# Factorization machine over 20,000 binary features: three matmuls of 17 columns in place of one of 51, and a last stage on ScalarE and VectorE

## The edit

Each product of a mask block with 51 columns becomes three products with 17 columns each, which add into the same 17 PSUM columns. ScalarE squares the 16 embedding columns of each slice of groups out of PSUM (scaled by the root of one half) and copies the linear column; VectorE's three steps of the last stage become one sum. One activation ahead of the loop loads ScalarE's table.

```diff
-            for n, (g0, g1) in ((0, (0, 4)), (2, (4, GROUPS))):
-                dve.wait_ge(s_acc, n + 1)
-                nc.vector.tensor_reduce(sums[:, g0:g1, :], parts[:, g0:g1, :, :], AX_X,
-                                        ALU.add).then_inc(s_fin, 1)
-            dve.wait_ge(s_fin, 2)
-            ev = sums[:, :, 0:DIM]
-            nc.vector.scalar_tensor_tensor(ev, ev, 0.5, ev, ALU.mult, ALU.mult).then_inc(s_fin, 1)
-            dve.wait_ge(s_fin, 3)
+            dve.wait_ge(s_copied, 1 + 2 * len(SLICES))
             nc.vector.tensor_reduce(y[:, :], sums[:, :, :], AX_X, ALU.add).then_inc(s_y, 1)
+
+        def scalar_program(act):
+            square = mybir.ActivationFunctionType.Square
+            act.wait_ge(s_ones, 1)
+            nc.scalar.activation(table_in, ones[0:1, 0:1], square).then_inc(s_copied, 1)
+            for n, (g0, g1) in enumerate(SLICES):
+                act.wait_ge(s_acc, n + 1)
+                nc.scalar.activation(sums[:, g0:g1, 0:DIM], acc[:, g0:g1, 0:DIM], square,
+                                     scale=math.sqrt(0.5)).then_inc(s_copied, 1)
+                nc.scalar.copy(sums[:, g0:g1, DIM:COLS], acc[:, g0:g1, DIM:COLS]).then_inc(s_copied, 1)
...
                 for j in range(g0, g1):
-                    last = nc.tensor.matmul(acc[:, j, 0:PARTS * COLS], mask[:, j * P:(j + 1) * P], w,
-                                            start=False, stop=stop)
+                    for part in range(PARTS):
+                        last = nc.tensor.matmul(acc[:, j, 0:COLS], mask[:, j * P:(j + 1) * P], w(part),
+                                                start=False, stop=stop and part == PARTS - 1)
                 return last
...
             for j in range(GROUPS):
-                nc.tensor.matmul(acc[:, j, 0:PARTS * COLS], ones[:, :],
-                                 weights[0:1, TILES + 1, :, :].rearrange("p k c -> p (k c)"),
-                                 start=True, stop=False).then_inc(s_seed, 1)
+                for part in range(PARTS):
+                    seed = nc.tensor.matmul(acc[:, j, 0:COLS], ones[:, :], weights[0:1, TILES + 1, part, :],
+                                            start=part == 0, stop=False)
+                seed.then_inc(s_seed, 1)
```

More of the change, by code:

```diff
@@ L1 @@
+import math
 from contextlib import ExitStack
@@ L65, in fm_kernel @@
         sums = sb("sums", [P, GROUPS, COLS], fp32)
+        table_in = sb("table_in", [1, 1], fp32)[:, :]
         y = sb("y", [P, GROUPS], fp32)
@@ L78, in fm_kernel @@
         s_acc = sem("s_acc")
-        s_fin = sem("s_fin")
+        s_copied = sem("s_copied")
         s_y = sem("s_y")
@@ L145, in vector_program @@
                      slice(0, n * BATCH)).then_inc(s_mask, 1)
-            parts = acc[:, :, 0:PARTS * COLS].rearrange("p j (k c) -> p j c k", c=COLS)
             for n, (g0, g1) in enumerate(SLICES):
@@ L169, in products @@
                 for j in range(g0, g1):
-                    last = nc.tensor.matmul(acc[:, j, 0:PARTS * COLS], mask[:, j * P:(j + 1) * P], w,
-                                            start=False, stop=stop)
+                    for part in range(PARTS):
+                        last = nc.tensor.matmul(acc[:, j, 0:COLS], mask[:, j * P:(j + 1) * P], w(part),
+                                                start=False, stop=stop and part == PARTS - 1)
                 return last
             def weights_of(t):
-                return weights[:, t, :, :].rearrange("p k c -> p (k c)")
+                return lambda part: weights[:, t, part, :]
             pe.wait_ge(s_prep, PREP_STEPS)
@@ L189, in tensor_program @@
                 rows = slice(j // per * REST, (j // per + 1) * REST)
[L190 to L193, removed]
+                for part in range(PARTS):
+                    nc.tensor.matmul(acc[:, j, 0:COLS], mask_rem[rows, j % per * P:(j % per + 1) * P],
+                                     weights[rows, TILES, part, :], start=False, stop=False)
             with pe.Fori(0, LOOPED) as r:
@@ L199, in tensor_program @@
                         last = products(masks[m][:, i * BATCH:(i + 1) * BATCH],
-                                        w.rearrange("p t k c -> p (t k c)"))
+                                        lambda part: w[:, :, part, :].rearrange("p t c -> p (t c)"))
                     last.then_inc(s_used, 1)
@@ L216, in fm_kernel @@
         vector_program(nc.vector)
+        scalar_program(nc.scalar)
         tensor_program(nc.tensor)
```

## What the kernel has to compute

```
BATCH, FEATURES, DIM = 1024, 20000, 16
mask   = (x > 0)                        # x is int32, 0 or 1
ev     = mask @ emb_w                   # 1024 x 16
sum_sq = mask @ sum(emb_w * emb_w, 1)
second = 0.5 * (sum(ev * ev, -1) - sum_sq)
y      = g_bias + mask @ bias_w + second
```

## Where the time went without the edit

| profiled execution | |
|---|---|
| its time | 200.86 us |
| its span in the trace | 199.5 us |
| DMA busy, 16 engines | 97.1% of the span, 418 GB/s |
| VectorE busy | 107.1 us (54%) |
| TensorE matmul busy, 1264 matmuls | 68.9 us (35%) |
| TensorE weight loads busy, 1264 loads | 58.1 us (29%) |
| granted TensorE clock | 1.00 throughout |
| chain that ended last | DMA 82%, VectorE masks 15%, TensorE 1% |

### Its profile

The page is one execution under the profiler, slowest core; times in us unless marked ns, Lnnn a source line. Parts: engine busy times, 40 slices in busy tenths (PEclk is TensorE's granted clock), DMA queues, the critical chain, the costliest instruction groups (busy, mean ns, idle before and its releaser), DMA issues.

```text
span 199.5 us, 2977 instructions
## 1 busy us (share of the span) xinstructions
PE 68.9 (35%) x1264; PEld 58.1 (29%) x1264; DVE 107.1 (54%) x93; POOL 0.4 (0%) x5
## 2 busy tenths in 40 slices
PE   0000165007501750273037303720471057027474
PEld 0000154006401640263026202620461046026463
DVE  0699594039504940592069107910890098059696
POOL 0000000000000000000000000000000000000000
DMA  6998999999999999999999999999999999899991
GB/s 222 475 515 374 397 434 447 460 434 486 460 434 420 420 420 420 420 420 420 420 420 434 460 448 434 486 447 434 420 434 420 394 425 483 379 414 420 401 401 47
DMA packets 2593, 83.31 MB, mean 418 GB/s; under 512 B 416, under 2 KB 672, under 8 KB 928
## 3 DMA queue, kind: packets, MB, share of 16 engines
q1 hardware_dynamic: 2592, 83.30, 97.1%
HBM read 83.30 MB, written 0.00 MB: 418 GB/s over the span
## 4 chain that ended last, share of the span: by engine, by line
DMA 82%; DVE 15%; PE 1%; SPq 1%; issue 0%
DMA x_ring<-x_all 82%; DVE masks L121 15%; PE acc L170 1%; SPq L89 0%; DVE sums L157 0%; SPq L87 0%; SPq L98 0%; DVE sums L162 0%; DVE y L164 0%
## 5 line engine op out<-in xcount | busy, mean ns | idle before, releaser
L170 PE MATMUL acc<-weights,masks 128*128 (+1 forms) x1240 | 67.5, 222 | 104.1 <-DVE masks L121 104.1
L121 DVE TENSOR_SCALAR masks<-x_ring 128x2048 bf16<-128x2048 int32 (+1 forms) x51 | 58.5, 1214 | 60.0 <-DMA x_ring<-x_all 59.8
L170 PEld LDWEIGHTS acc<-weights,masks 128*128 128x128 bf16 x1240 | 57.1, 120 | 114.6 <-issue 114.0
L121 DVE TENSOR_SCALAR masks<-x_first 128x2048 bf16<-128x2048 int32 x27 | 31.2, 1224 | 21.9 <-DMA x_first<-x_all 21.9
L181 PE MATMUL acc<-weights,ones 1*128 1x51 bf16 x8 | 0.5, 217 | 22.0 <-DVE weights L132 22.0
L181 PEld LDWEIGHTS acc<-weights,ones 1*128 1x128 bf16 x8 | 0.4, 114 | 22.0 <-DVE weights L132 22.0
L125 DVE TENSOR_TENSOR x_ring<-x_ring 128x2528 f32<-128x2528 f32 x1 | 2.8, 2793 | 6.7 <-DMA x_ring<-w_all 6.7
L130 DVE TENSOR_TENSOR x_ring<-x_ring,weights 128x2686 f32<-128x2686 f32 x1 | 3.0, 2957 | 0.0
L132 DVE TENSOR_TENSOR weights<-x_ring,weights 128x2686 bf16<-128x2686 f32 x1 | 3.0, 2957 | 0.0
L126 DVE TENSOR_REDUCE emb_sq<-x_ring 128x158 f32<-128x2528 f32 x1 | 2.8, 2786 | 0.0
L131 DVE CAST weights<-x_ring 128x2686 bf16<-128x2686 f32 x1 | 1.6, 1565 | 0.0
(11 more groups left out here) (5 smaller groups left out, 0.6 us busy)
## 6 DMA issues: line engine op xcount, KB each, us to landing
x_first<-x_all SPq DMA_DIRECT2D x1, 7296.0 KB, 22.7
x_ring<-x_all SPq DMA_DIRECT2D x1, 7168.0 KB, 46.4
x_first<-x_all SPq DMA_DIRECT2D x1, 4096.0 KB, 36.7
x_ring<-x_all SPq DMA_DIRECT2D x1, 2048.0 KB, 22.3
x_ring<-w_all SPq DMA_DIRECT2D x1, 1343.0 KB, 6.0
x_ring<-x_all SPq DMA_DIRECT2D x1, 1024.0 KB, 24.4
x_ring<-x_all SPq DMA_DIRECT2D x1, 512.0 KB, 25.2
x_ring<-x_all SPq DMA_DIRECT2D x1, 256.0 KB, 25.4
```

What stands on the lines that cost most here:

```text
L121: return nc.vector.tensor_scalar(masks[m][:, cols], x, 0.0, None, ALU.is_gt)
L170: last = nc.tensor.matmul(acc[:, j, 0:PARTS * COLS], mask[:, j * P:(j + 1) * P], w, start=False, stop=stop)
```

## A guess before measuring

The prediction took transfers to bound the kernel, with TensorE's work on the last chunks deciding the change: 200.89 + 2.2 (TensorE) - 0.2 (drain), about 203 us; predicted 203.0 us, range 201.0 to 213.2 us.

## Measured

Run time went up by 2.2%.

The changed kernel takes 205.32 us (median of 5 runs, 204.85 to 205.85) against 200.86 us (5 runs, 200.69 to 201.07): a ratio of 1.0223, 95% interval [1.0209, 1.0237], 4.46 us slower. The profiled execution took 205.85 us, the longest of the five; its span is 204.4 us.

The account below looks back on a forecast made before the run.

Parts of the forecast that it names:

- The piece: TensorE's 48 matmuls on two tiles: 1.39 us predicted at 29 ns each, so TensorE, not VectorE, paces a burst.
- TensorE's extra time behind the last large landing: Last 30 tiles, 24 matmuls each at 29 ns: 20.9 us from 178.09 us, ending about 199.2 for 196.98 us, 2.2 more.
- The way to no loss: Bursts: pitch below 24 ns, VectorE still pacing, only the shorter drain counting, 200.7 us; chances same 0.13, faster 0.05.
- The transfers keep their times: Earlier bursts: claimed to have room, a 16-tile chunk taking 11 us of about 19, so landings would not move.
- The drain: Behind the last matmul, 1.06 us before: ScalarE takes earlier groups while TensorE works, estimated to save 0.2 us.
- The estimate of 29 ns: TensorE's pitch at 17 columns, the open term: halfway between 14 ns (proportional to columns) and 43 ns (unchanged).

## Review

### Why the prediction was right in direction and too small in size

The prediction was slower by about 2.1 us, in a range of 201.0 to 213.2 us; the kernel became slower by 4.46 us, to 205.32 us, within the range. The main cause of the measured outcome is the one it named: with three times as many matmuls TensorE's work bounds the stage behind the last large landing, and there it needs 22.92 us where it needed 18.89 us. With one matmul of 17 columns per mask block in place of three, and the rest of the change as it is, the kernel took 200.40 us: all of the loss goes with the two others and the code that they add. What went wrong is the size, in two steps.

**The piece, predicted at 1.39 us, measured at 1.55 us on average from mask to mask.** A piece is two tiles of 128 features, here 48 matmuls. This is the term that was mis-sized: TensorE's extra time behind the last large landing was put at 2.2 us and was 4.03 us. The prediction reckoned 48 matmuls at 29 ns, one behind the other, with nothing between pieces. The matmuls themselves are cheaper than that: 26.7 ns, 1.28 us for a piece. Two things that it left out more than make up for it:

- The two mask buffers tie the engines together. VectorE can fill a buffer only when TensorE has done with it, and so a piece costs half of a whole round of a buffer. The round is 1.43 us from the start of its first matmul to the end of its last, 1.23 us of mask, and some 0.19 us of hand-overs; half of it is 1.42 us. With one weights' offset for all three parts, 1.43 us was measured. It wasn't enough to ask which engine is slower; with 1.28 and 1.23 us of work neither hides the other fully. The way to no loss that the prediction named, a pitch below 24 ns with VectorE pacing, has the same gap: by the same round, 48 matmuls 24 ns apart would still take some 1.36 us for a piece (an estimate), where VectorE alone gives one in 1.14 us. That the round sets the pace is worked out from the traces; no run changes the number of buffers.
- The loop works out the weights' offset in register steps between the matmuls, and each of the three parts has its own. At the start of a piece single matmuls stand between these steps and come 124 ns apart. With one offset for all three (the first part taken three times) the kernel took 203.75 us, 1.57 us less than the changed kernel; with the parts as the outer loop, so that eight matmuls stand between two steps, 204.29 us.

**"The transfers keep their times" failed.** TensorE's code became longer, and at about 31 us a packet of 16 KB of code was fetched amid the stream, which the kernel before does not show. One of the 16 parts of the chunk then in flight came 1.2 us behind the others, and later chunks kept the lag. The kernel before with 96 repeated seed matmuls (the first ones, that start the sums), and nothing else, showed the same fetch and took 201.75 us for 200.89 us: 0.86 us by the medians, with single runs between 0.4 and 1.0 us. ScalarE's table load, the other candidate, had no part in it: added alone to the kernel before, it left 200.94 us.

**The drain was right in its sign.** The last stage on ScalarE and VectorE was predicted to save 0.2 us; the traces show 0.38 us less between TensorE's end and the last sum. The kernel with one matmul of 17 columns per block has the same 0.38 us, and gained 0.53 us over the kernel before (200.93 us beside it).

By the traces, TensorE's 4.03 us are two terms: 2.57 us stay with one offset for the three parts (21.46 us for 18.89 us), which is the matmuls in the round of the two buffers, and 1.46 us go with the two further offsets. By the medians the register steps are 1.57 us, the code fetch 0.86 us and the rest of the change a gain of 0.53 us; what is left of the 4.46 us, 2.6 us, falls to the round. That last term is a remainder, near the 2.57 us of the traces, and it takes the parts as adding up, which no run shows by itself.

The estimate of 29 ns lay halfway between a price in proportion to columns (14 ns) and one that doesn't depend on them (43 ns). At 51 columns the trace shows 43 ns, at 17 columns 26.7 ns, each matmul with its own weight load. The Trainium skill, on the page "TensorE: Matmul & The Clock Gate", section "Back-to-back issue gap", gives a floor of about 25 ns between matmuls of 1 to 64 columns. The 17 columns here come close to it; the 51 columns, which lie in the same span, do not.

### What to carry to other kernels

When an engine off the critical path gets several times as many instructions, price it as the pace of the whole loop: its own work (48 matmuls in 1.28 us), the round through the buffers that it shares with the next engine (1.43 us), and the register steps between its instructions (1.55 us with all three). Keep register offsets out from between short instructions, by putting the loop that needs a new offset outside the one that doesn't. Where a stream of transfers bounds the kernel, look at the code too: in this kernel a longer program was fetched amid the stream, and writing out the last 47 tiles of the loop cost 6.8 us where its register steps cost 1.57 us.

### What the hardware showed that was not expected

- At the start of a piece, two matmuls with a register step between them start 124 ns apart, against 26.7 ns without one. Later in the same piece the same steps leave no gap, and with eight matmuls between two steps the 124 ns are gone at the start too.
- TensorE's longer code came in packets of 16 KB on a DMA queue of its own, q8. With one such fetch in the stream, one part of 16 landed 1.2 us behind the others in the changed kernel, and the kernel before, with longer code alone, took 0.86 us more. In straight code under a busy stream each 128 pairs of load and matmul were followed by a wait of 2.1 to 2.8 us, until x had landed: the kernel with its tail written out took 212.1 us where the loop took 205.32 us.
- The Trainium skill, on the page "Runtime: NRT & Kernel Launch", section "Instruction fetch mechanics", states that instructions are refilled in blocks of 16 KiB, 256 instructions, and that "The cost of crossing a 16 KiB boundary is one DMA tail-bump, mostly hidden." The size agrees with the packets and the 128 pairs here; the cost does not: the waits of 2.1 to 2.8 us stand where the DMA engines were 98% busy (178 to 195 us of the kernel with its tail written out).
